# Keeping the exponentials and masked exponentials of a two-layer graph network in PSUM instead of SBUF

## The diff under test

The SBUF buffers `ex` and `em` (128 x 64 float32 for each layer) go. Both names now stand for columns 256 to 511 of the PSUM bank `small`, which were free; the scores of both layers and the turned attention lie in columns 0 to 255 of the same bank. ACT writes `ex` there, DVE reads it, writes `em` there and reads that three times. One operation on single columns, the row sum with its small term, turns from a scalar-tensor-tensor instruction into a tensor-scalar instruction with the second column as a per-row operand. Order, semaphores and amounts of data are those of before.

```diff
@@ -126,8 +126,6 @@
-        ex = [sb(f"ex{i}", [P, NODES], f32) for i in range(LAYERS)]
-        em = [sb(f"em{i}", [P, NODES], f32) for i in range(LAYERS)]
@@ -163,6 +161,8 @@
         score = [small[:, NODES * i:NODES * (i + 1)] for i in range(LAYERS)]
         attT_ps = small[:, 128:256].bitcast(f16).rearrange("p (a i) -> p a i", a=2)
+        ex = [small[:, 256 + NODES * i:256 + NODES * (i + 1)] for i in range(LAYERS)]
+        em = [small[:, 384 + NODES * i:384 + NODES * (i + 1)] for i in range(LAYERS)]
@@ -551,7 +551,7 @@
-                act.activation(ex[layer][:, :], score[layer], ACT.Exp, bias=s[:, 1:2],
+                act.activation(ex[layer], score[layer], ACT.Exp, bias=s[:, 1:2],
                                scale=score_scale, accum_out=s[:, 2:3]).then_inc(exped[layer], 1)
@@ -959,7 +959,7 @@
             def mask_scores(layer, t):
                 dve.wait_ge(exped[layer], t.count())
-                dve.scalar_tensor_tensor(em[layer][:, :], ex[layer][:, :], 1.0, adjr[:, t.r, :], ALU.mult,
+                dve.scalar_tensor_tensor(em[layer], ex[layer], 1.0, adjr[:, t.r, :], ALU.mult,
                                          ALU.mult, accum_out=sm[layer][:, 3:4]).then_inc(em_done[layer], 1)
@@ -968,8 +968,8 @@
                 dve.tensor_scalar(s[:, 4:5], s[:, 3:4], 1e-20, None, ALU.max)
-                dve.scalar_tensor_tensor(s[:, 5:6], s[:, 2:3], ROW_EPS, s[:, 3:4],
-                                         ALU.mult, ALU.add).then_inc(sums_done[layer], 1)
+                dve.tensor_scalar(s[:, 5:6], s[:, 2:3], ROW_EPS, s[:, 3:4],
+                                  ALU.mult, ALU.add).then_inc(sums_done[layer], 1)
@@ -978,14 +978,14 @@
             def attention(layer, t):
                 s, e, a = sm[layer], em[layer], att[layer]
-                twice = e[:, :].unsqueeze(1).broadcast_to([P, 2, NODES])
+                twice = e.unsqueeze(1).broadcast_to([P, 2, NODES])
...
                 dve.tensor_scalar(a[:, HI, :, :], twice, s[:, 6:7], None, ALU.mult).then_inc(att_hi[layer], 1)
...
-                dve.scalar_tensor_tensor(scr[layer][:, :], e[:, :], s[:, 6:7], eye[:, :], ALU.mult, ALU.mult,
+                dve.scalar_tensor_tensor(scr[layer][:, :], e, s[:, 6:7], eye[:, :], ALU.mult, ALU.mult,
                                          accum_out=s[:, 8:9]).then_inc(diag_done[layer], 1)
                 dve.wait_ge(att_hi[layer], t.count())
                 dve.scalar_tensor_tensor(a[:, LO, :, :], twice, s[:, 6:7], a[:, HI, :, :], ALU.mult,
...
```

## The program it belongs to

```python
u = jnp.einsum('bid,bjd->bij', h, h) / temper
a = jax.nn.softmax(u, axis=-1)
delta = a * adjacency_matrix
attn = delta / (jnp.sum(delta, axis=-1, keepdims=True) + 1e-10)
...
diag_a = jnp.diagonal(attn, axis1=1, axis2=2)
ctx = jnp.einsum('bij,bjd->bid', attn * upper, hl) + diag_a[..., None] * hs + jnp.einsum('bij,bjd->bid', attn * lower, hr)
```

## Where the time went without the edit

| | |
|---|---|
| time, median of 3 runs | 1377.0 us (1376.3 to 1378.76) |
| span of the profiled execution | 1374.2 us |
| PE busy | 1190.4 us (87%) |
| DVE busy | 1210.6 us (88%) |
| POOL busy | 958.8 us (70%) |
| ACT busy | 811.5 us (59%) |
| PE busy between 300 and 1300 us | 923.55 of 1000 us, granted clock 1.00 |
| DVE busy between 300 and 1300 us | 937.41 of 1000 us |
| POOL busy between 300 and 1300 us | 752.83 of 1000 us |

### Profiler output for the unedited kernel

The page is one execution under the profiler, slowest core; times in us unless marked ns, Lnnn a source line. Parts: engine busy times, 40 slices in busy tenths (PEclk is TensorE's granted clock), DMA queues, the critical chain, the costliest instruction groups (busy, mean ns, idle before and its releaser), DMA issues.

```text
span 1374.2 us, 32826 instructions
## 1 busy us (share of the span) xinstructions
PE 1190.4 (87%) x9920; PEld 685.6 (50%) x9920; DVE 1210.6 (88%) x3756; ACT 811.5 (59%) x1567; POOL 958.8 (70%) x1749
## 2 busy tenths in 40 slices
PE   3555899999999999999999999999999999999984
PEld 1223555555555555555555555555555555555542
DVE  6455999999999999999999999999999999999974
ACT  2454666656656665666566556655666566656653
POOL 2244777777777777777777777777777777777763
PEclk9778999999999999999999999999999999999996
DMA  8000000000000000000000000000000000000000
GB/s 320 1 8 7 26 14 26 27 26 12 25 25 25 12 25 25 21 17 25 25 17 21 25 25 12 25 25 25 12 25 25 25 12 25 25 25 13 20 12 18
DMA packets 29562, 37.84 MB, mean 28 GB/s; under 512 B 11504, under 2 KB 28016, under 8 KB 29264
## 3 DMA queue, kind: packets, MB, share of 16 engines
q1 hardware_dynamic: 29520, 37.34, 8.4%
HBM read 24.74 MB, written 12.58 MB: 27 GB/s over the span
## 4 chain that ended last, share of the span: by engine, by line
POOL 50%; issue 26%; DVE 17%; PE 3%; ACT 3%; DVEq 1%; POOLq 1%; ACTq 0%
POOL co L410 8%; POOL cg L407 7%; POOL yg L431 5%; POOL sm L383 4%; POOL x L420 4%; POOL sm L369 4%; POOL sc L369 4%; POOL hrow L415 3%; DVE cx L1011 3%; POOL hrow L379 2%; POOL sy L369 2%; POOL s L369 2%; POOL keep L383 2%; POOL sm L401 1%; DVE sy L1094 1%
## 5 line engine op out<-in xcount | busy, mean ns | idle before, releaser
L748 PE MATMUL bank<-wg,hT 128*128 128x384 f16 x3456 | 621.6, 329 | 0.0
L748 PEld LDWEIGHTS bank<-wg,hT 128*128 128x128 f16 x3456 | 319.2, 98 | 220.3 <-issue 40.2
L431 POOL TENSOR_TENSOR yg<-y,gout 128x512 f32<-128x512 f32 x128 | 165.6, 1294 | 8.0 <-DVE y L1083 8.0
L768 PE MATMUL bank<-hv,attT 128*128 128x384 f16 x768 | 147.7, 329 | 1.9 <-DVE attT L1003 1.9
L410 POOL TENSOR_TENSOR co<-cg,lnb 128x384 f32<-128x384 f32 x128 | 139.2, 1087 | 10.0
L554 ACT ACTIVATE ex<-small,sm 128x64 f32<-128x64 f32 x128 | 39.9, 312 | 179.5 <-DVE sm L954 178.1
L547 ACT ACTIVATE hT<-turn 128x768 f16<-128x768 f16 x128 | 103.4, 808 | 70.3 <-PE turn L702 70.3
L756 PE MATMUL small<-ident,att 128*128 128x128 f16 x256 | 36.2, 223 | 124.2 <-DVE att L991 124.2
L996 DVE TENSOR_TENSOR hv<-bank,hv 128x384 f16<-128x384 f32 x256 | 140.8, 550 | 2.7 <-ACT hv L561 0.4
L369 POOL TENSOR_TENSOR sc<-sc,m_half 128x1 f32<-128x1 f32 x64 | 55.3, 865 | 123.9 <-DVE sc L1041 123.9
L407 POOL TENSOR_TENSOR cg<-cn,lnw 128x384 f32<-128x384 f32 x128 | 127.7, 998 | 6.0 <-DVE cn L1027 4.0
(11 more groups left out here) (120 smaller groups left out, 2681.1 us busy)
## 6 DMA issues: line engine op xcount, KB each, us to landing
xr<-x SPq DMA_DIRECT2D x64, 192.0 KB, 2.3
out<-res SPq DMA_DIRECT2D x64, 192.0 KB, 1.9
stage_gcn<-w_gcn SPq DMA_DIRECT2D x6, 576.0 KB, 6.7
stage_in<-w_in SPq DMA_DIRECT2D x1, 3072.0 KB, 16.1
adjr<-adj SPq DMA_DIRECT2D x64, 32.0 KB, 2.0
stage_gcn<-w_out SPq DMA_DIRECT2D x1, 1536.0 KB, 6.5
gout<-g_out SPq DMA_DIRECT2D x1, 512.0 KB, 9.9
lnw<-ln_w SPq DMA_DIRECT2D x1, 384.0 KB, 9.2
```

The source lines that it names most:

```text
L431: pool.tensor_tensor(yg[:, cols], y[:, cols], gout[:, cols], ALU.mult).then_inc(yg_done, 1)
L748: last = pe.matmul(bank[kind][:, 0:D], hT[layer][:, a, c, :], wg[:, layer, b, kind, c, :], start=False, stop=(n == 3 * KC - 1))
L768: last = pe.matmul(dst, attT[layer][:, kind, a, :], hv[layer][:, kind, b, :], start=(kind == UP and (a, b) == (HI, HI)), stop=(kind == LOW ...
```

## Expected

The prediction took TensorE's wait for VectorE's layer 0 attention as the bound: 1.42 us a step over 64 steps saves 91 us, 1377 to 1286 us, plus 4 us allowance gives 1290 us, range 1275 to 1325 us.

## On the chip

The kernel now needs 7.1% less time.

The kernel after the change takes 1280.38 us (median; 1277.63 to 1281.48), the kernel before, beside it, 1377.88 us (1376.3 to 1379.08). The ratio is 0.9288, with a 95% interval of 0.9275 to 0.93: 97.5 us faster. The spans of the profiled executions, 1374.2 us before and 1275.8 us after, differ by 98.4 us.

What follows compares the result with a forecast made beforehand.

Steps and rivals of the forecast that it cites:

- TensorE's wait for layer 0's attention sets the time: Steady stretch: TensorE waits 76.5 us over 202 turnings, about 1.5 us a step; only shortening VectorE's attention work there counts.
- GpSimd is what holds VectorE up: Layer 0's attention: GpSimd elementwise operations on SBUF stretch VectorE's diagonal to 0.95 us and low part to 1.09 us.
- where all its operands are in SBUF: Condition for GpSimd holding up a VectorE operation; an operand in PSUM was expected to free it.
- The freed operations cost what layer 1's cost: Layer 0's diagonal would fall from 0.95 to 0.28 us, its low part from 1.09 to 0.34 us.
- The sum: Whole kernel: 1.42 us a step over 64 steps make 91 us, 1377 to 1286 us; 4 us allowance gives 1290 us.
- the term for the wait: Layer 0's attention: diagonal saves 0.67 us and low part 0.75 us, together 1.42 us a step, 91 us over 64 steps.
- the 4 us: Allowance added to 1286 us for what is left of TensorE's wait and slightly dearer PSUM accesses.
- VectorE only just ahead of TensorE: Layer 0's attention: with 1.4 us less work VectorE comes barely before TensorE's need, one reason for the 4 us allowance.
- the bound itself: Layer 0's attention: high part and row sum add some saving, but TensorE can give back at most 1.5 us a step.
- The strongest counter-case: Operations stay held by `eye`, `att` and results in SBUF; PSUM accesses add 0.15 us a step, about 1387 us; slower: 0.05.

## Afterwards

### Why the prediction was right, and where its size was off

**The main cause.** In the kernel before, TensorE waited in each step of the steady part about 1.5 us for VectorE to finish layer 0's attention (76.5 us between 300 and 1300 us), because GpSimd's elementwise operations held up the VectorE operations that read the masked exponentials from SBUF. With the masked exponentials in PSUM those operations run freely, the wait is gone, and the time falls from 1377.88 to 1280.38 us. Moving the masked exponentials alone gave 1281.94 us, against 1378.45 us for the kernel before beside it. Moving the exponentials alone gave 1378.28 us, no change. Changing the row sum's instruction alone gave 1370.14 us.

**TensorE's wait for layer 0's attention sets the time: right.** The wait fell from 124.2 to 29.1 us over the whole execution, 95.1 us of the 98.4 us by which the span shrank. TensorE's busy share in the steady part rose from 92.4% to 99.8%, at the full granted clock before and after.

**GpSimd is what holds VectorE up: right.** With four GpSimd operations cut to 8 of 384 columns, and VectorE's program and operands untouched, the low part fell from a mean of 717 to 348 ns, the diagonal from 613 to 279 and the high part from 559 to 286, and the time to 1272.25 us. The held operations end where a GpSimd operation ends, plus a little: in each of the 46 steps of the kernel before between 300 and 1200 us, layer 0's high part by 0.08 us, its diagonal by 0.08 us and its low part by 0.15 us, for 128, 64 and 128 columns.

**The prediction's condition for the hold, "where all its operands are in SBUF": right for the operations that mattered, too wide as a rule.** A maximum over 1024 SBUF columns took 1201 to 1221 ns in all 64 tiles before, though GpSimd was working on SBUF beside it (1.00 us from 709.04 us, the maximum 1.21 us from 709.15 us). What was held has two tensor operands in SBUF (the diagonal, the low part, even the single-column row sum, which went from 150 ns to as much as 549), or is a tensor-scalar operation on float32 columns in SBUF (the high part). The row sum as a tensor-scalar with its second column as a per-row operand, the only change in that kernel, took 199 to 213 ns in all 128 instances: a per-row operand does not count as a second tensor. The Trainium skill, "SBUF — State Buffer", section "Who interferes with whom", draws this line: VectorE and GpSimd share one pair of SBUF ports, which an operation holds to its end, and VectorE needs it for a second SBUF input or in a two-port fast mode, while a reduction never does. The trace agrees on each of these kinds, with the numbers above.

**The freed operations cost what layer 1's cost: right, but for one.** The diagonal runs at 275 ns and the low part at 347, against 280 and 340 ns in layer 1 of the kernel before, where nothing held them. The high part does get dearer with its operand in PSUM, 351 ns against 286 from SBUF undisturbed. The Trainium skill, "VectorE: DVE Perf Modes", section "Why PSUM operands drop a tier", says that an operand in PSUM rules out the mode that takes two float32 elements at a time; the 65 ns fit with that. The price is paid 128 times, but ahead of TensorE's need.

**The sum: the term for the wait was too small.** The prediction counted 1.42 us a step, the excess of the diagonal and the low part alone, and took off 4 us for a remaining wait and dearer accesses, which made 1290 us and a saving of 87 us. The measured saving is 97.5 us. The whole wait was recovered: 76.5 us in 50.5 steps are 1.51 us a step, and 64 times that is 97 us. The high part and the row sum, which were held as well, made up the difference. Nothing of the 4 us was needed: the prediction had VectorE only just ahead of TensorE, and so it is, since the attention is ready 0.17 us before TensorE loads its weights for turning it, in the step looked at. That is enough to end the wait. The better estimate was the bound itself: once the freed time (1.42 us from two operations, more from the others) reaches the bottleneck's wait, the wait is the saving.

**The strongest counter-case, that the operations stay held because their other operand and their result are in SBUF, did not happen.** One operand in PSUM was enough.

### What to carry to other kernels

Where the same VectorE instruction on the same shape shows two durations, compare the end of the long one with the end of a GpSimd operation: if they coincide, time goes into a hold that no dependency and no idle column shows. Look at which operands are in SBUF; free PSUM columns for one input of a two-input operation, or a per-row operand in place of a tensor operand, take the operation out of the hold without changing the order of the work. Free the whole run of held operations together: freeing the first one of four alone gave 8.3 of the 97.5 us, and the next one still ended at the end of a GpSimd operation.

### What the runs showed of the hardware that was not expected

The hold seems to work in both directions. After the change, GpSimd's root on a single column takes a mean of 550 ns in the norms of the graph layers, but 854 ns where VectorE has just begun its 609 ns operation with two 384-column inputs in SBUF (L1048); it was 855 ns before. There it ends 0.41 us after that operation in 63 of the 64 tiles. No run changed the VectorE operation to test this.

Writing the masked exponentials to PSUM raises the reading of the accumulator behind it from 82 to 142 ns, while the operation itself hardly changes, 217 and 225 ns. With the masked exponentials alone in PSUM the reading takes 142 ns, with the exponentials alone 83 ns.

A hold can move to an operation that was free before. The 384-column tensor-scalar behind the row sum took 465 to 479 ns in the kernel before, where the row sum ahead of it absorbed the hold; after the change it took 469 to 1001 ns, with a median of 580. It cost TensorE nothing here, since the attention is still ready ahead of it.
